# Both degree histograms of a graph network moved into one pass, as bf16 one-hots of digits

## The chip, the core and the metric

The kernel runs on one core of one Trainium2 chip. The metric is the device time of one execution in microseconds (us). The engines are PE (TensorE: matmuls, with weight loads listed as PEld), DVE (VectorE), ACT (ScalarE), POOL (GpSimd) and SP (SyncE, which here only starts transfers). PE writes its products to the accumulator memory PSUM; everything else works in the on-chip memory SBUF.

## The reference

Four residual graph layers over 6250 nodes of 256 features and 100000 edges, sorted by their destination. Cut to what matters:

```python
def hop(h, W, hop_logits, row, col, val):      # layer 0, row = src, col = dst
    w = softmax(hop_logits)
    h1 = segment_sum(val[:, None] * (h @ W)[col], row)
    h2 = segment_sum(val[:, None] * h1[col], row)
    return relu(w[0] * h1 + w[1] * h2 + h)

x = x + hop(relu(layernorm(x)), ...)
h = relu(layernorm(x))                         # layer 1: GraphSAGE, three rounds
deg = segment_sum(ones, dst); inv_deg = where(deg > 0, 1 / max(deg, 1), 0)
for l in range(3):
    agg = segment_sum(h[src], dst) * inv_deg[:, None]
    h = h @ W_self[l] + agg @ W_neigh[l] + bias[l]      # relu after l = 0, 1
x = x + h
# layer 2: dinv = where(degree of src > 0, rsqrt(it), 0), a convolution by dinv[src] * dinv[dst]
# layer 3: 16 relations, gated messages, segment_sum by dst, relu
```

So two degree vectors are needed: how often each node occurs in `src` (for `dinv`) and in `dst` (for `inv_deg`).

## The kernel before

Nodes lie in 49 tiles of 128. Edges lie in 782 chunks of 128, eight chunks to a chunk group (98 groups). There are seven passes over the edges, `sums(0)` to `sums(6)`. A step is one (chunk, node tile) pair; a pass has 832 steps in 104 groups of 8. In a step PE multiplies a one-hot matrix of 128 edges x 128 nodes with 128 gathered rows of 256 fp32 values into a slot of `ps_sum`, and DVE adds the slot to the accumulator tile of the node tile (`acc`; in pass 1 `keep`). Passes 0, 1 and 5 go by `src` (indices `S_idx`, keys `S_key`), passes 2, 3, 4 and 6 by `dst` (`D_idx`, `D_key`).

Who does what in passes 1 to 6, per chunk group or group of steps:

- POOL (L847) starts eight indirect gathers, one for each chunk, into one quarter of `ring`, which holds four chunk groups. It waits for `staged`.
- ACT (L630) copies the eight columns of indices to `stage`, once PE's `half_sums` say that the quarter of the ring is free. In passes 1 and 6 ACT also scales the gathered rows by the edge weight (L616, eight instructions a chunk group). In ACT's order the scaling of chunk group c-3 stands just in front of the staging of group c.
- PE (L1474) waits for `arrived` (rows there, scaled where that is done), for `hots` (one-hots) and for `added` (slot free again), and does two halves of four steps.
- DVE makes the one-hots of the next group (`hot`, L1088: an fp32 comparison of 128 x 1024 elements; the row of numbers 0 to 127, `iota_ps`, lies in PSUM) and adds the eight slots (L1172), each addition waiting for the one before.

The degrees are counted in passes 1 (by `src`) and 2 (by `dst`): L1471 puts in front of each step's product another one, of the same fp32 one-hot matrix with a column of ones `ones_f`, into a column of `ps_h`. Every fp32 product shows as two weight loads and two matmuls.

Stages over the 49 node tiles lie between the passes. In them each engine walks a list of named steps over the tiles, and the instructions of an engine keep that order. The hop stage `HOP` comes between passes 1 and 2. DVE's `resid` (L1210) there adds `keep`, clipped at 0, and a tile of x, which SP loads (L475) into one of two buffers `nx`; SP also stores the sum (L479) and the next table (L483); POOL clears `acc` for pass 2, tile by tile, after `resid`. `acc` itself is idle from the end of its store as a table (L466, which pass 1 gathers from) until that clearing.

Of the kernel before, what the change touches and what calls it, by code (L numbers as in the profile page):

```python
# [132 lines left out]
def gnn(nc, x, src, dst, edge_type, w0, w1, L0_w, L0_hop, L1_ws, L1_wn, L1_b, L2_w, L2_b, L3_w, L3_g, out):  # L133
    ctx = ExitStack()
    with ctx:  # L135
# [45 lines left out]
        ones_b = sb("ones_b", [P, 1], BF16)  # L181
        ones_f = sb("ones_f", [P, 1])
        zeros = sb("zeros", [P, D])
# [7 lines left out]
        part = sb("part", [P, 1])  # L191
        nx = [sb(f"nx{b}", [P, D]) for b in range(2)]
        ny = [sb(f"ny{b}", [P, D]) for b in range(2)]
        nh = [sb(f"nh{b}", [P, D]) for b in range(2)]
        nhT = [sb(f"nhT{b}", [P, 2, P]) for b in range(2)]
# [65 lines left out]
        hot_T = [ps_T, ps_h]  # L261
        degrees = ps_h[:, 0:TILES]
        two_banks = [ps_sum[:, 4 * b:4 * b + 4, :].rearrange("p a b -> p (a b)") for b in range(2)]
# [37 lines left out]
        hist_in = sem("hist_in")  # L301
        x_in = sem("x_rows_in")
        misc_act = sem("small_scalar")
        misc_dve = sem("small_vector")
# [10 lines left out]
        msgs_out = [sem(f"messages_out{j}") for j in range(4)]  # L315
        hop_table_out = sem("hop_table_out")


# [69 lines left out]
        def _(sp):  # L388
# [79 lines left out]

            sp.wait_ge(added, GROUP + 2 * STEPS)

            def load_x(t, i, b):
                n = rows_of(t)
                if not first(t):
                    sp.wait_ge(HOP.v.sem, HOP.v.at("resid", t - 2))
                sp.dma_start(nx[b][0:n, :], node_rows(x, t, n)).then_inc(HOP.load[b], 16)  # L475

# [4 lines left out]
            def put_table(t, i, b):  # L481
                sp.wait_ge(HOP.s.sem, HOP.s.at("table", t))
                sp.dma_start(node_rows(tables[2], t), nt[b][:, :]).then_inc(HOP.store[b], 16)  # L483
            walk_sp([("load", 3), ("x", 2), ("store", -2)], dict(load=load_x, x=put_x, store=put_table))

# [393 lines left out]
        def _(dve):  # L879
# [14 lines left out]
            dve.sem_inc(psem("x_clear"), 1)  # L894
            step(nc.vector.memset(ones_f[:, :], 1.0))
            step(nc.vector.memset(eps[:, :], LN_EPS))
# [13 lines left out]

            def digits(nodes, hi):
# [12 lines left out]
            dve.sem_inc(cells_out, 1)  # L924
            digits(D_idx[:, 0:COLS], src_hi)

# [224 lines left out]
            def sums(l, key, into=acc):  # L1151

                row = tile_row[1 if key is S_key else 0]

                def hot(g, k, used):
                    dve.wait_ge(half_sums, 2 * used)
                    if l == 0:
                        dve.wait_ge(keys_ready, g + 1)
                    compare(onehot[:, GROUP * k:GROUP * (k + 1), :], iota_ps, P, key[:, ds(GROUP * g, GROUP)]
                            ).then_inc(hots, 1)  # L1160

                def group(g, k, last):
                    if not last:
                        hot(g + 1, 1 - k, LAP + l * GROUPS + g)
                    dve.load(tiles_r, row[0:1, ds(GROUP * g, GROUP)])
                    for h in range(2):
                        dve.wait_ge(half_sums, 2 * (LAP + l * GROUPS + g) + h + 1)
                        for j in range(h * HALF, (h + 1) * HALF):
                            t = dve.snap(tiles_r[j], min_val=0, max_val=TILES - 1)
                            dve.wait_ge(added, GROUP + l * STEPS + GROUP * g + j)  # L1170
                            a = tile(into, t)
                            nc.vector.tensor_tensor(a, a, ps_sum[:, j:j + 1, :], ALU.add).then_inc(added, 1)  # L1172
                def pair(it, i, c):
                    group(2 * it, 0, False)
                    group(2 * it + 1, 1, isinstance(it, int) and it == GROUPS // 2 - 1)
                if l in (2, 3, 4):
                    S = {2: HOP, 3: SAGE1, 4: SAGE2}[l]
                    dve.wait_ge(S.s.sem, S.s.at("table", TILES - 1))
                if l == 6:
                    dve.wait_ge(CONV.s.sem, CONV.s.at("gate", TILES - 1))  # L1180
                if l > 1:
                    small(nc.vector.tensor_copy(iota_ps, iota[:, :]))
                hot(0, 0, LAP + l * GROUPS)
                if l in own_products:
                    Q = own_products[l]
                    walk_pairs(dve, pair, Q.v, dict(fetch=fetch(Q), self=own(Q, l - 2)))
                else:
                    walk_pairs(dve, pair)
# [6 lines left out]
            small(nc.vector.tensor_scalar(S_w[:, 0:COLS], S_w[:, 0:COLS], hop[:, 4:5], None, ALU.mult))  # L1195
            dve.sem_inc(psem("S_w"), 1)
            sums(1, S_key, keep)
            dve.wait_ge(added, GROUP + 2 * STEPS)
            small(nc.vector.tensor_copy(deg_src[:, :], degrees))
            dve.sem_inc(psem("degrees"), 1)  # L1200
            small(nc.vector.tensor_scalar(dinv[:, :], deg_src[:, :], 1.0, None, ALU.max))
            dve.sem_inc(psem("deg"), 1)


            def resid(t, i, b):
                if not first(t):
                    dve.wait_ge(x1_out[b], 16 * i)
                    dve.wait_ge(HOP.v.sem, HOP.v.at("norm", t - 2))
                dve.wait_ge(HOP.load[b], 16 * i + 16)
                nc.vector.scalar_tensor_tensor(wide(ny[b]), tile(keep, t), 0.0, wide(nx[b]), ALU.max, ALU.add  # L1210
                                               ).then_inc(HOP.v.sem, 1)
            walk(dve, HOP.v, dict(resid=resid, stats=stats(HOP, lambda t, b: ny[b][:, :]), moments=moments(HOP),
                                rstd=rstd(HOP), norm=norm(HOP, lambda t, b: ny[b][:, :], lambda b: nh[b][:, :],
# [7 lines left out]
            for l, S in ((3, SAGE1), (4, SAGE2)):  # L1221
                dve.wait_ge(added, GROUP + l * STEPS)
                if l == 3:
                    small(nc.vector.tensor_copy(dtmp[:, :], degrees))
                    dve.sem_inc(psem("degrees"), 1)
                    small(nc.vector.tensor_scalar(inv_deg[:, :], dtmp[:, :], 1.0, None, ALU.max))
                    small(nc.vector.reciprocal(inv_deg[:, :], inv_deg[:, :]))
                    small(nc.vector.scalar_tensor_tensor(inv_deg[:, :], dtmp[:, :], 0.5, inv_deg[:, :], ALU.is_gt,
                                                         ALU.mult))
                Q = own_products[l - 1]  # L1230
# [76 lines left out]
        def _(pe):  # L1307
# [136 lines left out]
            def sums(l):  # L1444
                n = 1 if l in (0, 1, 5) else 0
                if l in (1, 2):
                    nc.tensor.matmul(ps_h[:, 0:P], zeros[:, 0:P], zeros[:, 0:P], start=True, stop=False,
                                     skip_group_check=True).then_inc(psem("counts_clear"), 1)
                    pe.wait_ge(psem("counts_clear"), l)

                def pair(it, i, c, between=None):
                    for k in range(2 * c, 2 * c + 2):
# [3 lines left out]
                        pe.load(slots_r, slot_row[n][:, ds(GROUP * g, GROUP)])  # L1456
                        if l in (1, 2):
                            pe.load(row_tiles, tile_row[n][:, ds(GROUP * g, GROUP)])
                        need = pe.value_load(need_row[n][:, ds(GROUP * g + GROUP - 1, 1)], min_val=1,
# [5 lines left out]
                        for h in range(2):  # L1465
                            pe.wait_ge(hots, l * GROUPS + g + 1)
                            pe.wait_ge(added, l * STEPS + GROUP * g + HALF * (h + 1))
                            for j in range(h * HALF, (h + 1) * HALF):
                                if l in (1, 2):
# [6 lines left out]
                            ins.then_inc(half_sums, 1)  # L1476
                if l not in own_products:
                    walk_pairs(pe, pair)
# [13 lines left out]
            for l, (S, n) in enumerate(((HOP, 1), (SAGE1, 2), (SAGE2, 3))):  # L1492
# [8 lines left out]
                pe.wait_ge(added, GROUP + (l + 2) * STEPS)  # L1501
                if l < 2:
                    pe.wait_ge(psem("degrees"), l + 1)
                walk(pe, S.t, dict(prod=prod, hT=turn(S)))
# [69 lines left out]
```

## Time and profile before

| what | us |
|---|---|
| median of 3 runs (9276.94 to 9279.41) | 9278.51 |
| the profiled execution | 9279.92 |
| its span in the trace | 9278.2 |
| PE busy in the span | 6461.4 (70%) |
| POOL busy | 5362.6 (58%) |
| DVE busy | 4693.2 (51%) |
| ACT busy | 2175.6 (23%) |

Shares are means over stages with different limits. The 1.7 us between the profiled execution's time and its span lie outside the instructions. The mean clock granted to PE is 0.778 of full speed.

### The profile page before, as it was taken

What the parts mean: (1) busy time and instruction counts of PE and PEld (TensorE: products, weight loads), DVE (VectorE), ACT (ScalarE), POOL (GpSimd) and SP (SyncE); (2) the same over time, 40 slices, a digit from 0 to 9 for tenths busy, and PEclk for the clock granted to TensorE, in tenths of its full rate; (3) what the DMA queues carried; (4) which work ended last, traced back from release to release, by engine and by line L of the source; (5) the groups of instructions that cost most, each with busy time, mean ns of one, the idle gap of its engine ahead of it and who ended that gap; (6) DMA issues with size and microseconds to landing.
All of it is one profiled execution on the core that took longest, in us unless ns stands there. A gap on an engine that the chain in (4) does not pass through costs nothing. (4 is left out here: it accounts for less than half of the span.)

```text
span 9278.2 us, 127367 instructions
## 1 busy us (share of the span) xinstructions
PE 6461.4 (70%) x22741; PEld 4859.1 (52%) x22766; DVE 4693.2 (51%) x9834; ACT 2175.6 (23%) x5885; POOL 5362.6 (58%) x5953
## 2 busy tenths in 40 slices
PE   6666656778989788887565565562555689975565
PEld 4444434557777567776444454442444444444444
DVE  7656557743334445544454545456444433334444
ACT  2555543322222400002000020001000034433332
POOL 0577740056666277775777767774777710037776
PEclk9988889965555677777888888886777799987777
DMA  2222246532222333333333333333333334433333
GB/s 60 91 106 106 106 141 199 183 119 85 86 84 90 110 105 105 105 105 92 105 105 105 99 105 105 105 105 110 105 105 105 105 130 136 136 122 105 105 105 116
DMA packets 570254, 1019.51 MB, mean 110 GB/s; under 512 B 107013, under 2 KB 394428, under 8 KB 570164
## 3 DMA queue, kind: packets, MB, share of 16 engines
q0 software_dynamic: 263648, 723.34, 25.4%
q1 hardware_dynamic: 295332, 288.31, 9.5%
q10 hardware_dynamic: 11184, 6.83, 0.3%
q8 instruction: 35, 0.57, 0.0%
q14 instruction: 55, 0.45, 0.0%
HBM read 757.50 MB, written 260.58 MB: 110 GB/s over the span
## 5 line engine op out<-in xcount | busy, mean ns | idle before, releaser
L1474 PE MATMUL ps_sum<-ring,onehot 128*128 x11648 | 4413.0, 526 | 1978.8 <-SPq L415 1092.1
L847 POOL DMA_INDIRECT ring<-table,stage x3920 | 3712.4, 947 | 1463.3 <-issue 1159.5
L1474 PEld LDWEIGHTS ps_sum<-ring,onehot 128*128 128x128 f32 x11648 | 2812.1, 262 | 2623.5 <-issue 2242.6
L1172 DVE TENSOR_TENSOR acc<-acc,ps_sum 128x256 f32 x4992 | 2097.6, 420 | 2645.6 <-PE ps_sum L1474 2045.2
L1471 PEld LDWEIGHTS ps_h<-ones_f,onehot 128*128 128x128 f32 x3328 | 982.6, 298 | 569.7 <-issue 336.9
L819 POOL DMA_INDIRECT by_src<-ring,stage x784 | 761.9, 972 | 349.6 <-issue 237.7
L847 POOL DMA_INDIRECT ring<-rel_table,stage x784 | 742.2, 947 | 279.5 <-issue 233.1
L1471 PE MATMUL ps_h<-ones_f,onehot 128*128 128x1 f32 x3328 | 656.0, 266 | 291.1 <-ACT ring L616 126.5
L1172 DVE TENSOR_TENSOR keep<-keep,ps_sum 128x256 f32 x832 | 350.0, 421 | 743.2 <-PE ps_sum L1474 653.8
L630 ACT COPY stage<-D_idx 128x8 int32 (+1 forms) x294 | 57.2, 197 | 2834.7 <-PE ps_sum L1474 2833.1
L1373 PE MATMUL ps_sum<-ring,nhT 128*128 128x512 f32 x1568 | 711.3, 596 | 0.6
L862 POOL COPY acc<-zeros 128x256 f32 (+1 forms) x245 | 103.3, 423 | 1052.0 <-ACT nh L741 706.7
L1420 PE MATMUL ps_sum<-acc,keep 128*128 x1664 | 505.8, 458 | 278.8 <-DVE keep L1098 277.8
L1088 DVE TENSOR_TENSOR onehot<-ps_M,D_key 128x1024 f32<-128x1024 f32 x520 | 631.6, 1215 | 6.3 <-issue 5.7
L1113 DVE TENSOR_TENSOR ring<-ring,ps_sum 128x256 f32 x832 | 348.7, 419 | 397.1 <-ACT ring L648 278.6
L1420 PEld LDWEIGHTS ps_sum<-acc,keep 128*128 128x128 f32 x1664 | 358.7, 226 | 357.4 <-issue 303.4
L630 ACT COPY stage<-early 128x8 int32 (+1 forms) x196 | 38.2, 197 | 1770.9 <-PE ps_sum L1474 1742.8
L1373 PEld LDWEIGHTS ps_sum<-ring,nhT 128*128 128x128 f32 x1568 | 287.3, 191 | 288.7 <-issue 271.8
L1088 DVE TENSOR_TENSOR onehot<-ps_M,early 128x1024 f32<-128x1024 f32 x312 | 380.5, 1220 | 65.0 <-ACT early L693 44.9
L1373 PE MATMUL ps_M<-W,nhT 128*128 128x256 f32 x1372 | 400.7, 418 | 5.2 <-PEq L78 0.3
L616 ACT ACTIVATE ring<-ring,D_w 128x256 f32<-128x256 f32 x784 | 323.3, 494 | 224.2 <-DMA ring<-rel_table,stage 222.9
L831 POOL CAST early<-ring 128x8 f32 (+1 forms) x98 | 18.8, 192 | 560.7 <-DMA ring<-by_src 560.7
(180 smaller groups left out, 4069.1 us busy)
## 6 DMA issues: line engine op xcount, KB each, us to landing
ring<-by_src SPq DMA_DIRECT2D x98, 1056.0 KB, 5.2
rel_table<-onehot SPq DMA_DIRECT2D x392, 256.0 KB, 2.1
ring<-table,stage POOLq DMA_INDIRECT x3920
table<-nt SPq DMA_DIRECT2D x196, 128.0 KB, 1.7
by_src<-ring,stage POOLq DMA_INDIRECT x784, 2.4
ring<-rel_table,stage POOLq DMA_INDIRECT x784
hD<-nh SPq DMA_DIRECT2D x49, 128.0 KB, 1.7
keep<-hD SPq DMA_DIRECT2D x1, 6272.0 KB, 23.2
```

What stands on the lines that cost most here:

```text
L616: ins = nc.scalar.activation(ring[:, j, 0:D], ring[:, j, 0:D], ACT.Copy, scale=weight[:, ds(GROUP * LAP * i + j, 1)])
L630: nc.scalar.copy(stage[:, GROUP * k:GROUP * (k + 1)], table[:, ds(GROUP * LAP * i + GROUP * k, GROUP)]).then_inc(staged, 1)
L819: nc.gpsimd.indirect_dma_start(out=by_src, out_offset=bass.IndirectOffsetOnAxis(ap=stage[:, slot:slot + 1], axis=0), in_=ring[:, slot, :], ...
L847: nc.gpsimd.indirect_dma_start(out=ring[:, slot, 0:D], out_offset=None, in_=table, in_offset=bass.IndirectOffsetOnAxis(ap=stage[:, slot:sl ...
L862: nc.gpsimd.tensor_copy(acc[:, ds(t, 1), :], wide(zeros)).then_inc(S.p.sem, 1)
L1088: return nc.vector.tensor_tensor(to, index.rearrange("p (o e) -> p o e", o=1).to_broadcast([P, GROUP, n]), values.rearrange("p (j o) -> p ...
L1113: nc.vector.tensor_tensor(a, a, ps_sum[:, j:j + 1, :], ALU.add).then_inc(row_added, 1)
L1172: nc.vector.tensor_tensor(a, a, ps_sum[:, j:j + 1, :], ALU.add).then_inc(added, 1)
L1373: ins = nc.tensor.matmul(to, h[:, k, :], w(k), start=(k == 0), stop=(k == 1))
L1420: ins = nc.tensor.matmul(ps_sum[:, HALF * h + j:HALF * h + j + 1, :], turned_hot[:, h, j * P:(j + 1) * P], acc[:, ds(t, 1), :], start=True ...
L1471: nc.tensor.matmul(degrees[:, ds(t, 1)], onehot[:, GROUP * (k % 2) + j, :], ones_f[:, :], start=False, stop=False, skip_group_check=True)
L1474: ins = nc.tensor.matmul(ps_sum[:, j:j + 1, :], onehot[:, GROUP * (k % 2) + j, :], ring[:, ds(slot, 1), 0:D], start=True, stop=True)
```

## The change

Both histograms are made in pass 1. A node number is split into a high digit (number / 128: the tile, 0 to 48) and a low digit (number mod 128). In front of pass 1 DVE makes the two digits of `D_idx` and `S_idx` as bf16 (12 small instructions). In pass 1 DVE makes for each group of eight chunks, and for each of the two index lists, a one-hot of the low digit (128 x 8 x 128, bf16) and of the high digit (128 x 8 x 49, bf16); PE multiplies them, 16 bf16 products a group of 128 x 128 by 128 x 49, summing in `ps_h`. The fp32 counts (L1471) go from passes 1 and 2. The calculation of `inv_deg` moves from the end of pass 2 to the end of pass 1. The one-hots lie in the space of `nx`, `ny`, `nh`, which is idle then. For that x no longer comes through `nx` in the hop stage: SP loads all of x into `acc`, as soon as `acc` has been stored as a table and `S_w` is ready, and `resid` reads it there.

```diff
-        nx = [sb(f"nx{b}", [P, D]) for b in range(2)]
-        ny = [sb(f"ny{b}", [P, D]) for b in range(2)]
-        nh = [sb(f"nh{b}", [P, D]) for b in range(2)]
+        nodes = sb("nodes", [P, 8, D])
+        nx, ny, nh, nt = ([nodes[:, 2 * q + b, :] for b in range(2)] for q in range(4))
...
-        degrees = ps_h[:, 0:TILES]
+        degrees = [ps_h[:, 64 * v:64 * v + TILES] for v in range(2)]
...
-            sp.wait_ge(added, GROUP + 2 * STEPS)
-
-            def load_x(t, i, b):
-                n = rows_of(t)
-                if not first(t):
-                    sp.wait_ge(HOP.v.sem, HOP.v.at("resid", t - 2))
-                sp.dma_start(nx[b][0:n, :], node_rows(x, t, n)).then_inc(HOP.load[b], 16)
+            sp.wait_ge(hop_table_out, 16)
+            sp.wait_ge(psem("S_w"), 1)
+            for t in range(0, TILES, OUT_TILES):
+                whole = min(OUT_TILES, N // P - t)
+                sp.dma_start(acc[:, t:t + whole, :], x[t * P:(t + whole) * P, :].rearrange("(t p) d -> p t d", p=P)
+                             ).then_inc(hop_x_in, 16)
+            sp.dma_start(acc[0:LAST_ROWS, TILES - 1, :], x[(TILES - 1) * P:N, :]).then_inc(hop_x_in, 16)
...
-            walk_sp([("load", 3), ("x", 2), ("store", -2)], dict(load=load_x, x=put_x, store=put_table))
+            walk_sp([("x", 2), ("store", -2)], dict(x=put_x, store=put_table))
...
+                def count(g):
+                    if not (isinstance(g, int) and g < 1):
+                        dve.wait_ge(hist_used, g)
+                    for v in range(2):
+                        compare(hi_hot[:, v], iota_ps[:, 0:TILES], TILES, digits[v][0][:, ds(GROUP * g, GROUP)])
+                        ins = compare(lo_hot[:, v], iota_ps, P, digits[v][1][:, ds(GROUP * g, GROUP)])
+                    ins.then_inc(hist_hots, 1)
+
                 def group(g, k, last):
                     if not last:
                         hot(g + 1, 1 - k, LAP + l * GROUPS + g)
+                    if l == 1:
+                        count(g)
...
+            for v, index in enumerate((D_idx, S_idx)):
+                for q, (value, op) in enumerate(((7, ALU.logical_shift_right), (P - 1, ALU.bitwise_and))):
+                    small(nc.vector.memset(digits[v][q][:, COLS:STEPS], float(P)))
+                    small(nc.vector.tensor_scalar(digit_int, index[:, 0:COLS], value, None, op))
+                    small(nc.vector.tensor_copy(digits[v][q][:, 0:COLS], digit_int))
             sums(1, S_key, keep)
             dve.wait_ge(added, GROUP + 2 * STEPS)
-            small(nc.vector.tensor_copy(deg_src[:, :], degrees))
+            dve.wait_ge(hist_used, GROUPS)
+            small(nc.vector.tensor_copy(deg_src[:, :], degrees[0]))
+            small(nc.vector.tensor_copy(dtmp[:, :], degrees[1]))
             dve.sem_inc(psem("degrees"), 1)
+            small(nc.vector.tensor_scalar(inv_deg[:, :], dtmp[:, :], 1.0, None, ALU.max))
+            small(nc.vector.reciprocal(inv_deg[:, :], inv_deg[:, :]))
+            small(nc.vector.scalar_tensor_tensor(inv_deg[:, :], dtmp[:, :], 0.5, inv_deg[:, :], ALU.is_gt, ALU.mult))
...
-                dve.wait_ge(HOP.load[b], 16 * i + 16)
-                nc.vector.scalar_tensor_tensor(wide(ny[b]), tile(keep, t), 0.0, wide(nx[b]), ALU.max, ALU.add
+                nc.vector.scalar_tensor_tensor(wide(ny[b]), tile(keep, t), 0.0, tile(acc, t), ALU.max, ALU.add
                                                ).then_inc(HOP.v.sem, 1)
+            dve.wait_ge(hop_x_in, 16 * (TILES // OUT_TILES + 1))
...
-                                if l in (1, 2):
-                                    t = pe.snap(row_tiles[j], min_val=0, max_val=TILES - 1)
-                                    nc.tensor.matmul(degrees[:, ds(t, 1)], onehot[:, GROUP * (k % 2) + j, :], ones_f[:, :],
-                                                     start=False, stop=False, skip_group_check=True)
...
+                        if l == 1:
+                            pe.wait_ge(hist_hots, g + 1)
+                            for v in range(2):
+                                for j in range(GROUP):
+                                    ins = nc.tensor.matmul(degrees[v], lo_hot[:, v, j, :], hi_hot[:, v, j, :],
+                                                           start=False, stop=False, skip_group_check=True)
+                            ins.then_inc(hist_used, 1)
```

## Rows read from the trace of the kernel before

**Rows 1.** Busy time by window: window, its length, each engine's busy time (instructions), granted clock.
```profile
1926.00:3140.00 1214.00, 1076.23 (x3328) 909.76 (x3328) 467.86 (x934) 339.69 (x880) 742.14 (x784) 0.50 0.27 85
8258.00:9253.00 995.00, 589.03 (x1664) 447.54 (x1664) 469.19 (x937) 340.09 (x879) 742.21 (x784) 0.74 0.35 103
```
**Rows 2.** Waits of POOL in pass 1: who for whom, us in total, times, longest.
```profile
POOL ring L847 <- ACT stage L630: 191.4, 44, 5.7
```
**Rows 3.** Waits of POOL in pass 6 (from 8250).
```profile
POOL ring L847 <- ACT stage L630: 46.4, 19, 40.9
```
**Rows 4.** POOL's gathers in passes 1, 2, 3, 6: count, min/median/max ns, first and last start.
```profile
L847 POOL DMA_INDIRECT ring<-table,stage x784: 941/947/1007, 1926.6 to 3102.5; - x196
L847 POOL DMA_INDIRECT ring<-table,stage x784: 942/947/1008, 3256.5 to 4237.9; - x196
L847 POOL DMA_INDIRECT ring<-table,stage x784: 942/947/1067, 4335.0 to 5315.7; - x196
L847 POOL DMA_INDIRECT ring<-rel_table,stage x784: 942/947/974, 8258.6 to 9238.5; - x196
```
**Rows 5.** Timeline of pass 1: start, length, engine, line, operation, count [idle before <-releaser].
```profile
2506.03 0.20 ACT L630 COPY stage<-early 128x8 int32 x1 [11.06 <-PE ps_sum L1474]
2506.15 3.30 ACT L616 ACTIVATE ring<-ring,early 128x256 f32<-128x256 f32 x8
2507.01 0.95 POOL L847 DMA_INDIRECT ring<-table,stage  x1 [4.78 <-ACT stage L630]
2509.79 0.58 PE L1471 MATMUL ps_h<-ones_f,onehot 128*128 128x1 f32 x2 [3.88 <-ACT ring L616]
...
2512.79 1.20 PE L1474 MATMUL ps_sum<-ring,onehot 128*128 x2
...
2514.07 1.20 PE L1474 MATMUL ps_sum<-ring,onehot 128*128 x2
```
**Rows 6.** Timeline of pass 0, DVE's comparisons of consecutive groups.
```profile
1501.78 1.23 DVE L1088 TENSOR_TENSOR onehot<-ps_M,early 128x1024 f32<-128x1024 f32 x1
...
1507.20 1.22 DVE L1088 TENSOR_TENSOR onehot<-ps_M,early 128x1024 f32<-128x1024 f32 x1
...
1513.01 1.22 DVE L1088 TENSOR_TENSOR onehot<-ps_M,early 128x1024 f32<-128x1024 f32 x1 [0.32 <-issue]
```
**Rows 7.** Groups by line and shape, DVE: busy us, mean ns | idle before.
```profile
L1088 DVE TENSOR_TENSOR onehot<-ps_M,early 128x1024 f32<-128x1024 f32 x312 | 380.5, 1220 | 65.0 <-ACT early L693 44.9 <-issue 19.4 <-PE ps_sum L1474 0.3
L1098 DVE COPY keep<-ps_T 128x512 f32<-128x512 f32 x104 | 71.0, 683 | 0.0
L970 DVE TENSOR_SCALAR keep<-early,iota 128x784 bf16<-128x784 f32 x49 | 30.7, 629 | 6.8 <-DVE keep L980 0.3
```
**Rows 8.** Timeline of the sort, PE's bf16 products (granted clock 1.00).
```profile
52.44 0.33 PE L1327 MATMUL ps_h<-ones_b,keep 128*128 128x1 bf16 x7
```
**Rows 9.** Timeline of pass 6, one group of steps.
```profile
9014.69 6.44 PE L1474 MATMUL ps_sum<-ring,onehot 128*128 x16 [3.66 <-DVE onehot L1088]
```
**Rows 10.** Timeline of DVE at the ends of passes 1, 2 and 3.
```profile
3140.01 0.21 DVE L1199 COPY deg_src<-ps_h 128x49 f32<-128x49 f32 x1
...
4264.94 0.21 DVE L1224 COPY dtmp<-ps_h 128x49 f32<-128x49 f32 x1
...
4266.63 1.45 DVE L1236 SCALAR_TENSOR_TENSOR ny<-acc,inv_deg,keep 128x256 f32<-128x256 f32 x3
...
5326.65 1.45 DVE L1236 SCALAR_TENSOR_TENSOR ny<-acc,inv_deg,keep 128x256 f32<-128x256 f32 x3
```
**Rows 11.** The hop stage's additions of x: first and last start; what DVE waited for.
```profile
L1210 DVE SCALAR_TENSOR_TENSOR ny<-keep,nx x49: 394/425/426, 3142.0 to 3245.6; 128x256 f32<-128x256 f32 x49
...
  DMA nx<-in_x_dram: 35.6, 45
```
**Rows 12.** The first node stage's statistics, from the instructions on acc.
```profile
L1032 DVE BATCH_NORM_STATS2 st<-acc x49: 417/421/428, 183.9 to 270.2; 128x6 f32 x40, 128x6 f32<-128x256 f32 x9
```
**Rows 13.** Transfers: KB each, us from issue to landing.
```profile
keep<-hD SPq DMA_DIRECT2D x1, 6272.0 KB, 23.2
```

More of the change, by code:

```diff
@@ L181, in gnn @@
         ones_b = sb("ones_b", [P, 1], BF16)
-        ones_f = sb("ones_f", [P, 1])
+        digits = [[sb(f"digit{v}{q}", [P, STEPS], BF16) for q in range(2)] for v in range(2)]
         zeros = sb("zeros", [P, D])
@@ L191, in gnn @@
         part = sb("part", [P, 1])
-        nx = [sb(f"nx{b}", [P, D]) for b in range(2)]
-        ny = [sb(f"ny{b}", [P, D]) for b in range(2)]
-        nh = [sb(f"nh{b}", [P, D]) for b in range(2)]
+        nodes = sb("nodes", [P, 8, D])
+        nx, ny, nh, nt = ([nodes[:, 2 * q + b, :] for b in range(2)] for q in range(4))
+        hist_row = nodes[:, :, :].rearrange("p a b -> p (a b)")
+        lo_hot = hist_row[:, 0:GROUP * P].bitcast(BF16).rearrange("p (b j e) -> p b j e", b=2, e=P)
+        hi_hot = hist_row[:, GROUP * P:GROUP * (P + TILES)].bitcast(BF16).rearrange("p (b j e) -> p b j e", b=2, e=TILES)
+        digit_int = hist_row[:, 0:COLS].bitcast(I32)
         nhT = [sb(f"nhT{b}", [P, 2, P]) for b in range(2)]
@@ L302, in gnn @@
         x_in = sem("x_rows_in")
+        hist_hots, hist_used = sem("hist_onehots_ready"), sem("hist_onehots_used")
         misc_act = sem("small_scalar")
@@ L316, in gnn @@
         hop_table_out = sem("hop_table_out")
+        hop_x_in = sem("hop_x_rows_in")
         groups_of = [-(-(CHUNK_GROUPS - k) // LAP) for k in range(LAP)]
@@ L894, in _ @@
             dve.sem_inc(psem("x_clear"), 1)
-            step(nc.vector.memset(ones_f[:, :], 1.0))
             step(nc.vector.memset(eps[:, :], LN_EPS))
@@ L909, in small, with high_digits @@
                 dve.wait_ge(misc_dve, m[0])
-            def digits(nodes, hi):
+            def high_digits(nodes, hi):
                 small(nc.vector.tensor_scalar(hi.bitcast(I32), nodes, 7, None, ALU.logical_shift_right))
@@ L924, in _ @@
             dve.sem_inc(cells_out, 1)
-            digits(D_idx[:, 0:COLS], src_hi)
+            high_digits(D_idx[:, 0:COLS], src_hi)
             def find_steps(k):
@@ L1222, in _ @@
                 dve.wait_ge(added, GROUP + l * STEPS)
[L1223 to L1229, printed above, removed]
                 Q = own_products[l - 1]
@@ L1445, in sums @@
                 n = 1 if l in (0, 1, 5) else 0
-                if l in (1, 2):
+                if l == 1:
                     nc.tensor.matmul(ps_h[:, 0:P], zeros[:, 0:P], zeros[:, 0:P], start=True, stop=False,
                                      skip_group_check=True).then_inc(psem("counts_clear"), 1)
-                    pe.wait_ge(psem("counts_clear"), l)
+                    pe.wait_ge(psem("counts_clear"), 1)
                 def pair(it, i, c, between=None):
@@ L1456, in pair @@
                         pe.load(slots_r, slot_row[n][:, ds(GROUP * g, GROUP)])
-                        if l in (1, 2):
-                            pe.load(row_tiles, tile_row[n][:, ds(GROUP * g, GROUP)])
                         need = pe.value_load(need_row[n][:, ds(GROUP * g + GROUP - 1, 1)], min_val=1,
@@ L1468, in pair @@
                             for j in range(h * HALF, (h + 1) * HALF):
-                                if l in (1, 2):
-                                    t = pe.snap(row_tiles[j], min_val=0, max_val=TILES - 1)
-                                    nc.tensor.matmul(degrees[:, ds(t, 1)], onehot[:, GROUP * (k % 2) + j, :], ones_f[:, :],
-                                                     start=False, stop=False, skip_group_check=True)
                                 slot = pe.snap(slots_r[j], min_val=0, max_val=LAP * GROUP - 1)
@@ L1476, in pair @@
                             ins.then_inc(half_sums, 1)
+                        if l == 1:
+                            pe.wait_ge(hist_hots, g + 1)
[4 more added lines that the diff above has]
+                            ins.then_inc(hist_used, 1)
                 if l not in own_products:
@@ L1501, in _ @@
                 pe.wait_ge(added, GROUP + (l + 2) * STEPS)
-                if l < 2:
-                    pe.wait_ge(psem("degrees"), l + 1)
+                if l < 1:
+                    pe.wait_ge(psem("degrees"), 1)
                 walk(pe, S.t, dict(prod=prod, hT=turn(S)))
```

## The prediction

> **What bounds the kernel now.** I looked first at each pass by itself (busy time by window). In pass 1 PE is busy for 1076 of 1214 us, twice the instructions of pass 6 (3328 against 1664), at a granted clock of 0.50, that is 1.2 GHz throughout; pass 6, which also scales its rows by weights, takes 995 us [rows 1]. So these two passes are to be compared. The waits of POOL tell why they differ: in pass 1 its gathers waited 191.4 us for ACT's staging copy [rows 2]; in pass 6 46.4 us, of which 40.9 is one wait ahead of the pass, so 5.5 inside it [rows 3]. The starts of the gathers say the same: in passes 2, 3 and 6 the first and last of 784 lie 981.4, 980.7 and 979.9 us apart, 1.251 us each, which is POOL's own pace; in pass 1 1175.9 us [rows 4]. The timeline of pass 1 shows what POOL waits for. PE needs 1.28 us a step (2512.79 to 2514.07), 10.24 us a group; staging waits for PE's sums, scaling stands behind staging in ACT's order (3.30 us), and PE starts its next group 0.34 us after the scaling, 3.76 us after the staging copy [rows 5]. So pass 1 goes round a ring of PE, ACT and POOL, with PE as its longest part. Pass 2 carries the same counts and still runs at POOL's pace: the counts cost something there only after the last gather.
>
> **Pass 1, what goes.** The 832 fp32 counts go from PE. Pass 6 shows the group without them: 6.44 us in one of its slower examples [rows 9].
>
> **Pass 1, what comes on PE.** Sixteen bf16 products a group. The nearest row is the sort's: seven bf16 products on different weights in 0.33 us at clock 1.00 [rows 8], so 16 in 0.75; I double it for 1.2 GHz, 1.5. The upper bound is the price of the removed fp32 ones in a fresh start, 0.29 each [rows 5], 4.6 us a group. With 1.5 PE has 7.9 us a group, with 4.6 it has 11.0. I take 1.5, since the sort's row has the same type and the weights' full width.
>
> **Pass 1, what comes on DVE.** Four comparisons a group. The low digit's has the shape of the existing one, 128 x 1024 with a PSUM input: 1.22 us. The high digit's has 392 elements: from 512 elements at 0.683 and 1024 at 1.22 the slope is 1.05 ns, which gives 0.56 [rows 7]. Together 2 x (1.22 + 0.56) = 3.56 us. The bf16 output in L970 costs 0.629 for 784 elements; at that rate the four would take 2 x (0.82 + 0.31) = 2.3, the lower bound. I take 3.56, because L970 reads SBUF alone and the new ones read the row of numbers in PSUM. The Trainium skill, VectorE: DVE Perf Modes, section The perf-mode tier table, gives bf16 tensor_tensor in SBUF twice the rate and holds any PSUM operand at the single rate. The trace agrees as far as it goes: L1088 takes 1.22 and L970 0.629. By the double rate the four would take 1.8 us and DVE would be far from any bound; by the single rate it is close to one.
>
> What DVE does already in a group takes 5.42 us when nothing holds it (1501.78 to 1507.20 in pass 0), 5.81 in the next group, with a wait [rows 6]. So 5.42 + 3.56 = 8.98 us, at worst 5.81 + 3.56 + two new handshakes of 0.3 (the size of the idle in that row) = 9.97. POOL's pace is 979.9 / 104 = 9.42 a group. So POOL should set the pace, with DVE at 95% of it: that is the tightest number here. The new wait on `hist_used` should be met, since PE does its histogram while DVE still adds the last four slots and makes the next one-hot (1.22 us).
>
> **The ring.** 3.76 + 6.44 = 10.2 us in the worst alignment, against 8 x 1.251 = 10.0 for POOL. That looks too tight, but pass 6 has this same ring, the same scaling and the same sums, and lost 5.5 us [rows 3]. I put 10 us, for the histogram behind the sums and a busier DVE.
>
> **Pass 1, the sum.** First gather at 1926.6, as before, + 979.9 + 10 = 2916.5 for the last. Behind it pass 6 needs 14.5 us (9238.5 to 9253, where the window ends with the last addition [rows 1, 4]); two more groups of comparisons add 7.1: 2938.1. The load of x into `acc` starts with the gathers; a transfer of this size took 23.2 us [rows 13], so it delays the first rows by something between 0 and 20 us. Four chunk groups, 40 us, are gathered before POOL needs anything from PE, so most of this is covered: 3 us. End at 2941, where before it is 3140.0 [rows 10]: -199 us. The digits ahead of the pass (12 small instructions, at most some 7 us by the 0.629 us of L970 [rows 7]) lie under the first gathers and their scaling, and cost nothing; uncovered, 7 us.
>
> **Behind pass 1.** `inv_deg` moves here: from the copy at 4264.94 to the first addition at 4266.63 it takes 1.7 us [rows 10]. +1.7.
>
> **Hop stage.** The additions of x run from 3142.0 to 3245.6, 2.16 us a tile, and DVE waits 45 times, 35.6 us in all, for the load [rows 11]. SP loses one of three transfers per tile, 49 issues, and gets eight in pass 1, where its queue is empty. What is next late is the loop through DVE's statistics, ACT's root and ReLU and PE's transposes. The first node stage has that loop and its input in `acc`: 183.9 to 270.2, 1.80 us a tile [rows 12]. 48 x 0.36 = -17 us; between 0 (if SP's stores set the pace) and -35.6.
>
> **Pass 2.** Its gathers stay. Behind the last one it needs 4237.9 to 4266.63, 28.7 us; pass 3 needs 11.0 [rows 4, 10]. -17.8 us, the 1.7 above among them.
>
> **Sum.** -199 + 1.7 - 17 - 17.8 = -232. From the profiled execution's 9279.9 (span 9278.2 and 1.7 around it; the median is 1.4 lower): 9048; against the median **9047 us**.
>
> **Rivals.**
> - *DVE becomes the bound of pass 1.* For it: 8.98 against 9.42 leaves 5%, and each handshake counts. At 9.97 the pass takes 1037 instead of 979.9 us, +57, of which 17 are already in the sum as stalls and tail: 9087.
> - *The ring keeps its loss.* Before, PE's own 104 x 10.24 = 1065 became 1213 from the first gather on, 14% more. If two near-equal partners (POOL, DVE) lose as much, 979.9 becomes 1116 where I have 1014: 9149. Expensive bf16 products (11.0 us on PE) end in about the same place. Against it: pass 6.
> - *The rest gains less.* The x load delays pass 1 by its whole time or the hop stage gains nothing: +17 to +20, 9066.
> - *Slower.* The comparisons run at half the rate, because two-byte results are written, or reads of the PSUM row collide with PE's writes to `ps_sum`: 5.42 + 7.12 = 12.5 us a group, 1304 us plus 20 at the ends against 1014: 9357. It turns into a loss from about 11.8 us a group, (1014 + 232 - 20) / 104. Against it: L970 writes bf16 without such a price, and the present L1088 reads the same PSUM row while PE writes.
>
> **Chances.** Forecast 0.55, DVE as the bound 0.22, less from the rest 0.09, ring 0.10, slower 0.04. Anything within 0.2% (19 us, about what a measurement can tell from no change) would need 214 us of the gain to vanish: 0.01. The range takes in the forecast, its lower ends (no stalls -10, hop stage -18 more) and the first and third rivals: 9020 to 9110; it leaves out the ring's full loss and the slower case, 0.14.
>
> **What would show it.** Right: the gathers of pass 1 span 980 to 1000 us and wait under 30 for staging; DVE is busy for some 840 us in the pass (468 + 370) and PE for less than 800; the additions of x lie 1.8 us apart and wait for no transfer; the last gather of pass 2 is 11 us from the next stage. Wrong: gathers of pass 1 that still pause at staging while DVE has no idle time (first rival) or PE and DVE both have some (second); comparisons over 1.4 us for 1024 elements; bf16 products over 0.15 us from one to the next.

## The result, and the profile after

The changed kernel takes 9032.85 us (median of 4 runs, 9029.91 to 9033.95) against 9277.73 for the kernel before beside it (9262.84 to 9279.41): ratio 0.974, 95% interval 0.9728 to 0.9751. Forecast were 9047 us and a range of 9020 to 9110.

Below are the busy times by window of the changed kernel, in pass 1 and in pass 2 (columns as in [rows 1]).

```profile
1925.00:2925.00 1000.00, 607.88 (x3328) 483.92 (x3328) 797.68 (x1353) 342.44 (x880) 741.16 (x784) 0.79 0.36 109
3027.00:4019.00 992.00, 578.26 (x1860) 448.92 (x1860) 493.73 (x1033) 18.56 (x94) 740.99 (x783) 0.80 0.36 104
```

Pass 1 lasts 1000 us where it was 1214 [rows 1]. PE makes as many instructions as before (3328) and is busy for 608 us in place of 1076; the granted clock is 0.79 in place of 0.50. DVE has 330 us more.

The gathers of POOL in pass 1 with what they waited for, and in pass 2:

```profile
L852 POOL DMA_INDIRECT ring<-table,stage x784: 942/946/1004, 1925.0 to 2905.0; - x196
...
  ACT stage L635: 7.3, 24
...
L852 POOL DMA_INDIRECT ring<-table,stage x784: 942/946/1052, 3025.4 to 4006.3; - x196
```

The first and last gather of pass 1 lie 980.0 us apart (1175.9 before [rows 4]), POOL's own pace; the wait for staging is 7.3 us where it was 191.4 [rows 2].

PE's timeline in the same stretch, two groups:

```profile
2511.57 6.42 PE L1485 MATMUL ps_sum<-ring,onehot 128*128 x16 [3.30 <-ACT ring L621]
2517.83 0.58 PE L1492 MATMUL ps_h<-nodes 128*128 128x49 bf16 x16
2521.61 6.52 PE L1485 MATMUL ps_sum<-ring,onehot 128*128 x16 [3.21 <-DVE onehot L1092]
2527.97 0.57 PE L1492 MATMUL ps_h<-nodes 128*128 128x49 bf16 x16
```

The sums of a group take what pass 6 showed [rows 9]; the 16 products of both histograms take 0.57 us. DVE at the end of the pass, where nothing holds it any more:

```profile
2899.52 1.22 DVE L1092 TENSOR_TENSOR onehot<-ps_M,early 128x1024 f32<-128x1024 f32 x1
2900.66 3.29 DVE L1092 TENSOR_TENSOR nodes<-ps_M,digit 128x392 bf16<-128x392 f32 x4
2903.86 4.35 DVE L1186 TENSOR_TENSOR keep<-keep,ps_sum 128x256 f32 x8
2908.13 1.22 DVE L1092 TENSOR_TENSOR onehot<-ps_M,early 128x1024 f32<-128x1024 f32 x1
...
2924.72 0.21 DVE L1219 COPY deg_src<-ps_h 128x49 f32<-128x49 f32 x1
...
2926.06 0.21 DVE L1224 SCALAR_TENSOR_TENSOR inv_deg<-dtmp,inv_deg 128x49 f32<-128x49 f32 x1
...
4018.52 1.45 DVE L1253 SCALAR_TENSOR_TENSOR nodes<-acc,inv_deg,keep 128x256 f32<-128x256 f32 x3
```

From one one-hot to the next are 8.61 us (2899.52 to 2908.13), with four comparisons in 3.29. The pass ends with the copy at 2924.72, and the stage behind pass 2 begins at 4018.52. In the hop stage DVE waits for no transfer any more (35.6 us before [rows 11]). Its additions of x, with their first and last start:

```profile
L1233 DVE SCALAR_TENSOR_TENSOR nodes<-keep,acc x49: 392/425/427, 2927.1 to 3014.9; 128x256 f32 x40, 128x256 f32<-128x256 f32 x9
```

So much for the stages. The spans of the two profiled executions (9278.2 and 9028.1) differ by 250.1 us, and these parts hold 248.1 of it:

| part | before, us | after, us | difference | forecast |
|---|---|---|---|---|
| until the first gather of pass 1 | 1926.6 | 1925.0 | -1.6 | 0 |
| pass 1, first to last gather | 1175.9 | 980.0 | -195.9 | -186 (10 of stalls), +3 for the load of x |
| behind the last gather of pass 1 | 37.5 | 19.7 | -17.8 | -15.9 |
| copy of the degrees to first addition of x | 1.9 | 2.4 | +0.4 | +1.7 |
| additions of x, first to last | 103.6 | 87.8 | -15.8 | -17 |
| to the last gather of pass 2 | 992.3 | 991.4 | -0.9 | 0 |
| behind the last gather of pass 2 | 28.7 | 12.2 | -16.5 | -17.8 |

### The profile page after: what moved, and what is told of

The parts are those of the page before. It is cut to its first block and busy times, and to the rows that moved or that the text cites. A ratio compares the mean times of both kernels' runs of the same rounds, so it can differ in the third digit from the quotient of the medians.

```text
span 9028.1 us, 122770 instructions
## 1 busy us (share of the span) xinstructions
PE 5697.3 (63%) x21099; PEld 4139.9 (46%) x21100; DVE 5025.8 (56%) x10261; ACT 2174.0 (24%) x5885; POOL 5355.8 (59%) x5953
## 5 line engine op out<-in xcount | busy, mean ns | idle before, releaser
L1485 PE MATMUL ps_sum<-ring,onehot 128*128 x11648 | 3759.9, 491 | 2750.4 <-SPq L420 1422.1
L1485 PEld LDWEIGHTS ps_sum<-ring,onehot 128*128 128x128 f32 x11648 | 2858.7, 253 | 3621.2 <-issue 3072.6
L1186 DVE TENSOR_TENSOR keep<-keep,ps_sum 128x256 f32 x832 | 349.2, 420 | 195.9 <-PE ps_sum L1485 95.4
L621 ACT ACTIVATE ring<-ring,early 128x256 f32<-128x256 f32 x784 | 323.3, 494 | 230.5 <-DMA ring<-table,stage 229.8
L1390 PE MATMUL ps_M<-W,nhT 128*128 128x256 f32 x1372 | 373.4, 395 | 5.0 <-PEq L78 0.3
L1092 DVE TENSOR_TENSOR nodes<-ps_M,digit 128x392 bf16<-128x392 f32 (+1 forms) x416 | 342.0, 883 | 0.0
```

The lines of the kernel that those rows point to most:

```text
L621: ins = nc.scalar.activation(ring[:, j, 0:D], ring[:, j, 0:D], ACT.Copy, scale=weight[:, ds(GROUP * LAP * i + j, 1)])
L1092: return nc.vector.tensor_tensor(to, index.rearrange("p (o e) -> p o e", o=1).to_broadcast([P, GROUP, n]), values.rearrange("p (j o) -> p ...
L1390: ins = nc.tensor.matmul(to, h[:, k, :], w(k), start=(k == 0), stop=(k == 1))
```

## The experiments

"Pass 1" below is the time from its first gather to the copy of the degrees: 1213.4 us before, 999.7 after. A time without a number of runs is that of one run.

**The two parts alone.** First only x in `acc`, in the kernel before (its loads and one operand):

```diff
-                nc.vector.scalar_tensor_tensor(wide(ny[b]), tile(keep, t), 0.0, wide(nx[b]), ALU.max, ALU.add
+                nc.vector.scalar_tensor_tensor(wide(ny[b]), tile(keep, t), 0.0, tile(acc, t), ALU.max, ALU.add
```

> The kernel before, with x of the hop stage loaded into the accumulator tiles as in the change, the fp32 counts as they were. Theory (the parts add up): the additions of x fall from 2.16 to 1.83 us a tile, -16 us; the load of x makes the first rows of pass 1 some 3 us later, and since PE sets pass 1 here that is paid: -13 us in all, pass 1 about 1216 us from the first gather to the copy of the degrees. Rival (the hop stage got faster in the changed kernel because the histograms were gone): nothing gained.

9259.23 us (10 runs) against 9275.04 (13 runs), ratio 0.998, interval 0.9971 to 0.999: 16 us less, where the theory had 13. The additions of x take 88.9 us from first to last; pass 1 keeps its clock of 0.50 and takes 1217.0 us. Then the reverse, the histograms without x in `acc` (the same lines undone in the changed kernel):

> The changed kernel, with x loaded tile by tile in the hop stage as before (behind the last histogram product, whose space the buffers share). Theory: pass 1 stays at 1000 us from the first gather to the copy of the degrees, the hop stage is back at 2.16 us a tile: +16 to +18 us against the changed kernel, about 9050. Rival (the load of x at the start of pass 1 costs that pass something that is hidden in its end): less than +16, pass 1 shorter by 3 us or more.

9046.42 us (4 runs), ratio 0.9752 (0.9735 to 0.9768): 13.6 us more than the changed kernel. That is below the theory's 16 to 18, but these four runs alone lie 10 us apart. Pass 1 takes 1002.0, no shorter than with the load of x, against the rival: the load costs no time there. The two parts add up: 15.8 us alone and 228.6 alone, each against 9275.04, and 244.9 together.

**The changed kernel without histograms**, to see what they still cost (both degree counts are left out):

```diff
-                    if l == 1:
-                        count(g)
```

> The changed kernel without the one-hots of the digits and without the histogram products; it leaves out both degree counts, so every degree is 0. Theory (POOL sets pass 1, the histogram costs only its work behind the last gather): the gathers span 980 us as in the changed kernel, the work behind the last one falls from 20 to 12 to 15 us: -5 to -8 us. Rival (DVE at over 90% or the ring takes something all along the pass): the gathers span less than 975 us.

9023.41 us, 9 less than the changed kernel's median, and pass 1 995.5, of which 979.8 are the gathers. The histograms cost 4 us behind the last gather (15.7 in place of 19.7; the theory had 12 to 15) and none while POOL gathers; the rest of the 9 is little more than the spread of the changed kernel's runs (4 us). PE's sums by themselves run at a clock of 0.75.

**The fp32 counts put back into pass 1**, beside the histograms, into an unused column:

```diff
+                                if l == 1:
+                                    nc.tensor.matmul(ps_h[:, 120:121], onehot[:, GROUP * (k % 2) + j, :], ones_f[:, :],
+                                                     start=False, stop=False, skip_group_check=True)
```

> The changed kernel with the 832 fp32 products of one column put back into pass 1, into a column that nothing reads. Theory (the fp32 products made PE the bound of pass 1): PE has 10.2 + 0.6 us a group, the pass is back at 1210 to 1280 us, +210 to +280. Rival (not their number, but the clock of 1.2 GHz that went with them made pass 1 slow): if the other products keep the granted clock near 0.8, a group takes 6 to 8 us and the pass stays within 20 us of 1000.

9250.93 us, +218: the counts alone bring the loss back. By window, and PE's timeline:

```profile
1926.00:3148.00 1222.00, 1048.92 (x4992) 888.73 (x4992) 797.54 (x1352) 339.67 (x880) 740.88 (x784) 0.59 0.30 89
...
2512.64 0.42 PE L1487 MATMUL ps_h<-ones_f,onehot 128*128 128x1 f32 x2
2512.92 1.20 PE L1490 MATMUL ps_sum<-ring,onehot 128*128 x2
2513.92 0.42 PE L1487 MATMUL ps_h<-ones_f,onehot 128*128 128x1 f32 x2
```

The steps are again 1.28 us long, but the clock is down too, at 0.59. Of such a step the count takes 0.28 (2512.64 to 2512.92) and the sum 1.00, more than the 6.42 / 8 = 0.80 that it takes on average in the changed kernel. In the kernel before PE also read the node tile's number for each count; here the column is fixed, and the step is the same, so that read is not what the step is made of. Two causes are mixed here: more products, and a lower clock for all of them. The next three runs, all of them the kernel before with its fp32 counts, separate the two.

**Wider counts**: the count products 64 columns wide (ones, and 63 columns of zeros), in both passes.

```diff
-        ones_f = sb("ones_f", [P, 1])
+        ones_f = sb("ones_f", [P, 64])
...
-                                    nc.tensor.matmul(degrees[:, ds(t, 1)], onehot[:, GROUP * (k % 2) + j, :], ones_f[:, :],
+                                    nc.tensor.matmul(ps_h[:, ds(t, 64)], onehot[:, GROUP * (k % 2) + j, :], ones_f[:, :],
```

> The kernel before, with 64 columns instead of one in the fp32 count products (ones and 63 columns of zeros, which change nothing). Theory (the length of PE's work made pass 1 slow): 63 columns more cost some 0.2 us a step at 1.2 GHz, 12 us a group, and the pass grows from 1213 to 1300 to 1400 us. Rival (the granted clock of 0.50 in pass 1 came with products of one column and made it slow): the clock rises to 0.7 or more, a step falls to 0.75 us or less, 6 us a group, and the pass falls to about 1010 us at POOL's pace: -200 us with nothing else changed.

9070.25 us: my theory fell. With more work in each count the kernel lost 205.6 us (before beside it 9275.81). Window of pass 1 and PE's timeline:

```profile
1924.00:2944.60 1020.60, 720.61 (x3328) 612.93 (x3328) 466.96 (x934) 341.49 (x880) 740.86 (x784) 0.84 0.34 101
...
2515.13 0.53 PE L1472 MATMUL ps_h<-ones_f,onehot 128*128 128x64 f32 x2
2515.45 1.17 PE L1475 MATMUL ps_sum<-ring,onehot 128*128 x2
2516.41 0.53 PE L1472 MATMUL ps_h<-ones_f,onehot 128*128 128x64 f32 x2
...
2518.10 0.65 PE L1475 MATMUL ps_sum<-ring,onehot 128*128 x2
2518.59 0.33 PE L1472 MATMUL ps_h<-ones_f,onehot 128*128 128x64 f32 x2
2518.76 0.65 PE L1475 MATMUL ps_sum<-ring,onehot 128*128 x2
```

As many instructions as before, each count a wider one, at 0.84. Within one group the step is first 1.28 us (2515.13 to 2516.41) and then 0.66 (2518.10 to 2518.76): the two levels, 1.2 and 2.4 GHz. In the kernel before the clock was 0.50 throughout the pass [rows 1], and the step 1.28 [rows 5].

**More products, counts untouched.** That run changed the count itself. Here it stays one column wide, and behind each PE multiplies zeros into columns that nobody reads (not shown: one product ahead of the pass, which clears these columns):

```diff
+                                    nc.tensor.matmul(ps_h[:, 256:512], zeros[:, 0:P // 2].bitcast(BF16),
+                                                     zeros[:, 0:P].bitcast(BF16), start=False, stop=False,
+                                                     skip_group_check=True)
```

> The kernel before with its one-column fp32 counts as they were; behind each count of passes 1 and 2 PE makes one more product, of zeros in bf16 (128 x 256), into unused columns of the counts' PSUM tile: 8 a group, nothing of the output changes. Theory (what cost the time in pass 1 is the granted clock of 0.50, and it rises when PE works more densely, whatever the work is): the clock of pass 1 rises to 0.7 or more, the pass shrinks from 1213 to 1020 to 1060 us although PE does more, total 9070 to 9130. Rival (it is the shape of the count product itself that the 64 columns changed, or the length of PE's work): the clock stays at 0.50, each group gets longer by 8 products at 1.2 GHz, some 1.7 us, and the pass takes 1213 + 104 x 1.7 = about 1390 us, total about 9450.

9070.0 us, 204 us less than the kernel before (9273.84, 7 runs), with 832 more products in pass 1. Its window and a few steps:

```profile
1925.90:2946.00 1020.10, 734.04 (x4160) 627.64 (x4160) 467.65 (x935) 341.69 (x880) 741.70 (x784) 0.84 0.34 101
...
2513.91 0.42 PE L1473 MATMUL ps_h<-ones_f,onehot 128*128 128x1 f32 x2
2514.20 0.37 PE L1475 MATMUL ps_h<-zeros 128*128 128x256 bf16 x1
...
2515.22 0.42 PE L1473 MATMUL ps_h<-ones_f,onehot 128*128 128x1 f32 x2
...
2518.00 0.28 PE L1473 MATMUL ps_h<-ones_f,onehot 128*128 128x1 f32 x2
...
2518.68 0.28 PE L1473 MATMUL ps_h<-ones_f,onehot 128*128 128x1 f32 x2
```

The fp32 counts are all there, and the step is 1.31 us at one level and 0.68 at the other. What they cost the kernel before was the level. That step at 0.68 makes 5.4 us a group, counts and zeros included, against 10.24.

**Sixteen columns**, for what lies between:

> The kernel before with count products 16 columns wide (ones and 15 zero columns) where they had one and, in the earlier run, 64. Theory (the clock follows how much PE works): the granted clock of pass 1 lies between 0.50 and 0.84, and the pass between 1020 and 1213 us, total 9070 to 9270; a value in the middle would say that it follows by degrees. Rival (any width but one column frees the clock): as with 64 columns, 0.84, about 1015 us, total 9065.

9237.89 us, and 0.54 over pass 1. Stretches of 100 us in it:

```profile
2020.00:2120.00 100.00, 80.22 (x247) 66.47 (x246) 35.67 (x71) 26.90 (x70) 62.44 (x67) 0.50 0.29 87
2120.00:2220.00 100.00, 95.52 (x371) 81.47 (x369) 51.28 (x103) 37.30 (x97) 74.59 (x80) 0.65 0.35 103
2220.00:2320.00 100.00, 80.14 (x248) 66.48 (x246) 34.49 (x68) 25.35 (x66) 59.51 (x64) 0.50 0.27 82
```

The clock stays at 0.50 for long stretches and leaves it now and then; the gathers follow (64 to 80 in 100 us). So the theory's interval holds, near the end where the kernel before lies, and the rival fell.

**The simpler edit with x in `acc`** (64 columns, and the lines of the first experiment):

> The kernel before with two edits: count products 64 columns wide, and x of the hop stage in the accumulator tiles. No histogram out of digits. Theory (the two parts are independent): 9070 - 16 = 9054 us, that is some 21 us more than the changed kernel; pass 1 about 1020 us, hop stage 88 us. Rival (the load of x in pass 1 costs something once the pass is no longer held up by PE, or the higher clock of PE makes the hop stage's gain smaller): 9062 to 9075.

9049.34 us (4 runs), ratio 0.9761 (0.9745 to 0.9777), 5 us below the theory's sum. Pass 1 takes 1020.2. The changed kernel is 16.5 us faster in the medians and 20.5 us in pass 1, where its gathers wait 7.3 us for staging and these 28.9. The intervals of the two ratios just overlap, so the traces carry this more than the times.

**DVE's margin.** One more comparison of 128 x 1024 a group in the changed kernel, then all four twice, into tiles that are idle in the pass:

```diff
+                        if v == 0:
+                            compare(more_lo[v], iota_ps, P, digits[v][1][:, ds(GROUP * g, GROUP)])
```

> The changed kernel with one more comparison of 128 x 1024 a group on DVE, into a place that nothing reads: 1.14 us more from start to start. Theory (DVE's slack against POOL is 9.42 less 8.61 us a group): 9.75 us a group is over POOL's pace, 104 x 9.75 = 1014, and some 20 at the ends: the pass takes 1035 us, +35. Rival (near-equal partners lose as before, 14%): +100 and more. Rival (what counts is the pace of a chunk group, 10.0 us): only the end grows, +5 to +10.

> The changed kernel with all four comparisons of the histograms made twice, the second time into places that nothing reads: 8.61 + 3.2 = 11.8 us a group on DVE. Theory (DVE alone sets the pass from there on): 104 x 11.8 + 20 = 1250 us, +250, about the time before the change. Rival (the comparisons overlap with something that waits anyway): +150 or less.

9070.98 us with one more (+38), pass 1 1040.4; 9288.41 with four more (+256), pass 1 1253.2. The unhindered group of 8.61 us gives 9.83 us with one more (1.22) and 11.90 with four more (3.29), that is 1022 and 1238 us for 104 groups, and the end of the pass comes on top; without them it is 895, below POOL's 980. With 1.22 us more a group, beyond the margin of 0.8 (9.42 less 8.61), DVE has taken over as the bound; less than 1.22 was not run.

**The row of numbers in SBUF**, first as bf16, then as fp32, in place of PSUM:

```diff
-                        ins = compare(lo_hot[:, v], iota_ps, P, digits[v][1][:, ds(GROUP * g, GROUP)])
+                        ins = compare(lo_hot[:, v], iota_b[:, :], P, digits[v][1][:, ds(GROUP * g, GROUP)])
```

> The changed kernel with the row of numbers that the histograms compare with as bf16 in SBUF instead of fp32 in PSUM. By the tier table (two-byte data in SBUF at twice the rate): 0.6 to 0.7 us for 1024 elements instead of 1.22, 1.5 us less a group, the end of the pass shorter by 3 to 5 us, the gathers unchanged. Rival (an operand that is repeated, with no step along the row, keeps the single rate): 1.1 to 1.2 us and no change of time. A third way (two inputs from SBUF hold up POOL): gathers over 0.95 us each.

> The changed kernel, its four new comparisons reading the row of numbers as fp32 from SBUF in place of PSUM; the digits stay bf16. Theory (two SBUF inputs of a comparison hold up POOL's gathers, whatever the type of the row): POOL's gathers take 1.02 to 1.08 us on average in pass 1 as with the bf16 row, the pass takes 1060 to 1090 us, total 9090 to 9125. Rival (the slow gathers came with the bf16 row alone): gathers 0.947 us, the pass about 1000 us, total 9033.

9109.77 us with bf16 (+77) and 9118.38 with fp32 (+86); pass 1 1079.7 and 1083.0. With both rows a group's four comparisons take 3.31 us, so bf16 inputs gave no double rate. What got longer is POOL's gathers: 822.7 us (bf16) and 825.6 us (fp32) for 784, 1.05 us each in place of 0.946. Pass 1 by window, bf16 row and fp32 row (POOL is the fifth engine):

```profile
1923.00:3002.70 1079.70, 632.17 (x3328) 504.55 (x3328) 802.39 (x1353) 342.94 (x880) 822.70 (x784) 0.76 0.34 101
1925.00:3008.00 1083.00, 631.86 (x3328) 504.31 (x3328) 802.32 (x1352) 342.79 (x880) 825.55 (x784) 0.76 0.34 101
```

Timeline with the bf16 row:

```profile
2404.40 0.95 POOL L853 DMA_INDIRECT ring<-table,stage  x1 [0.30 <-issue]
2405.38 3.31 DVE L1093 TENSOR_TENSOR nodes<-iota_b,digit 128x392 bf16<-128x392 bf16 x4
2405.66 1.10 POOL L853 DMA_INDIRECT ring<-table,stage  x1 [0.30 <-issue]
2407.06 1.31 POOL L853 DMA_INDIRECT ring<-table,stage  x1 [0.30 <-issue]
2408.67 0.95 POOL L853 DMA_INDIRECT ring<-table,stage  x1 [0.30 <-issue]
```

and with the fp32 row:

```profile
2405.83 3.31 DVE L1092 TENSOR_TENSOR nodes<-iota,digit 128x392 bf16<-128x392 f32 x4
2406.66 1.68 POOL L852 DMA_INDIRECT ring<-table,stage  x1 [0.30 <-issue]
2408.65 1.31 POOL L852 DMA_INDIRECT ring<-table,stage  x1 [0.30 <-issue]
2410.26 0.95 POOL L852 DMA_INDIRECT ring<-table,stage  x1 [0.30 <-issue]
```

A gather that meets a comparison with two inputs in SBUF takes up to 1.98 us; one that meets the same comparison with its row in PSUM never took more than 1.00 in pass 1. The type of the row makes no difference. Of the expectations of the bf16 row the double rate failed, the single rate came true without the unchanged time that went with it, and the third way, slower gathers, happened; the theory of the fp32 row held. The Trainium skill, SBUF — State Buffer, section SBUF: two separate sides, describes this: VectorE and GpSimd share a pair of ports, and an operation of VectorE with two SBUF inputs takes it against one of GpSimd that reads SBUF. The trace agrees, 1.05 against 0.946 us.

## Why the prediction was right, and where its cause was not

**The number** was 14 us too high, inside the range, and the parts went where the sum had them (table above). **The step that failed** is in the first part: "So pass 1 goes round a ring of PE, ACT and POOL, with PE as its longest part", put down to twice the instructions. PE was the longest part, but mainly by the level that its clock stayed on: at the higher level a group of PE, counts and all, takes 5.4 us in place of 10.24. The prediction saw 0.50 and 0.74 [rows 1] and took them for a condition of the pass, not as what the change would move. Pass 1 in the runs that change PE's products:

| beside the sums, PE makes | granted clock | PE busy, us | pass 1, us |
|---|---|---|---|
| fp32 counts of one column (before) | 0.50 | 1076 | 1213 |
| the same, 16 columns | 0.54 | 1014 | 1172 |
| counts of one column and the histograms | 0.59 | 1049 | 1222 |
| nothing | 0.75 | 585 | 996 |
| the histograms (after) | 0.79 | 608 | 1000 |
| counts of 64 columns | 0.84 | 721 | 1020 |
| counts of one column and products of zeros | 0.84 | 734 | 1020 |

The two lowest lines keep every count and still gain 193 us of the change's 214. Of the last 20, most are longer waits of the gathers for staging (30 us in place of 7), with PE busy for over 100 us more; whether the counts or the added columns and products cause them was not separated. The sum came out right because its 6.44 us a group [rows 9] were taken from pass 6, where the clock is 0.74: the level was in the row, unnamed. So the number was right by the choice of that row and not by knowing the cause, which is luck.

What the counts' removal would give at the lower level, no run shows; it can only be worked out. With their 0.28 us off each step of 1.28 and the clock left alone, a group of PE is 8 x 1.00 + 0.88 = 8.9 us, and with the other 3.76 us of the ring 12.6, above the 10.0 that POOL needs. But that sum runs high: for the kernel before it gives 14.0, where 12.0 were measured (1175.9 / 98). So some of the loss would have stayed, and how much is open.

There was a sign of the clock's part in the trace before. Its pass 2 has the same counts, and its window reads:

```profile
3300.00:4200.00 900.00, 785.07 (x3233) 672.03 (x3231) 455.13 (x951) 17.78 (x90) 680.91 (x720) 0.73 0.36 105
```

The clock is 0.73 there. I wrote "Pass 2 carries the same counts and still runs at POOL's pace" and did not ask for its clock, nor for what else PE does in that pass: 196 instructions of node products, four for each node tile, stand between the groups. In this window, and then two windows at 0.50, the first behind the last node product of pass 2 (4192.7), the second in pass 1:

```profile
L1373 PE MATMUL ps_M<-W,nhT 128*128 128x256 f32 x192 | 73.6, 525 | 0.0
...
4201.00:4262.00 61.00, 61.00 (x192) 52.38 (x192) 24.72 (x51) 0.39 (x2) 28.68 (x31) 0.50 0.27 77
...
2120.00:2220.00 100.00, 100.00 (x315) 85.96 (x314) 42.45 (x85) 31.18 (x81) 65.72 (x71) 0.50 0.30 93
```

Once the node products are over, the counts and sums of pass 2 run at 0.50 to the end, as in pass 1. And in both windows PE makes its steps without a pause, 61 of 61 and 100 of 100 us: pauses between the groups are not what keeps its clock down there. The Trainium skill, TensorE: Matmul & The Clock Gate, section Part 1: The HAM clock gate (the "warmup" mystery), has the half rate as the state at rest, which work on the array ends. The traces agree in that more products raised the clock; they differ in that PE worked without a pause for 100 us and stayed at 0.50, and there the measurement decides: a busy PE in the profile doesn't say that the clock is up. What the chip measures to choose the level, these runs don't settle.

**Terms of the sum that were off.** "I put 10 us" for stalls in the ring: none were measured, the gathers lie 980.0 us apart. The bf16 products at 1.5 us a group, "I double it for 1.2 GHz": 0.57, or 0.88 at the low clock (fp32 counts put back). The load of x, "3 us": the first scaling comes 3.2 us later (16.1 us behind the first gather in place of 12.9), but the gathers ahead of it hide that. `inv_deg` 1.7: 0.4, since a wait of 1.39 us for x that stood in the same place went. The comparisons, 3.56 us forecast and 3.29 measured, and DVE's group, 8.98 and 8.61, were near. Hop stage (-17, measured -15.8) and the end of pass 2 (-17.8, measured -16.5) held, the first also alone (-16 in its own run).

**The rivals.** *DVE becomes the bound*: not at four comparisons, but with one more, and with four more, as those runs show. *The ring keeps its loss*: no, 7.3 us of waits. *The rest gains less*: no. *Slower*: a comparison that writes bf16 has the ordinary price. Eight of them make 11.9 us a group, and that kernel takes 9288 us against 9276, so the turning point was well placed ("from about 11.8 us a group"), as far as one run of each can tell. Of its second reason, reads of the PSUM row that collide with PE, nothing is seen: the four comparisons take 3.29 us with the row in PSUM and 3.31 with it in SBUF, and the row in PSUM is what keeps the gathers fast. On the double rate: the prediction weighed the Trainium skill, VectorE: DVE Perf Modes, section The perf-mode tier table, which gives a tensor_tensor with bf16 operands in SBUF twice the rate. These comparisons did not get it: 3.31 us with bf16 and with fp32 alike. In them a row and a digit are each read as a repeated one, of which the table says nothing, so this speaks for such operands only. And L970, which the prediction set beside the table, is an operation with one tensor input: its 0.629 us say nothing of a tensor_tensor.

## What to carry to other kernels

When a stage is bound by TensorE, read its granted clock beside its busy time: here PE was busy for 100 of 100 us at half the clock. Compare with a stage that makes the same products, and look at what else TensorE does there: counts and sums ran at 0.73 with node products among them and at 0.50 without. Raising the level was worth some 190 us, with every product that was blamed still there. A cheap probe is to give TensorE more to do (wider or idle products): if the stage gets faster, it was the clock. If it doesn't, little is shown: 16 columns gained 36 us, and the 16 products of the histograms beside the counts gained nothing in pass 1. And before an operand moves from PSUM to SBUF, look at who else uses VectorE's and GpSimd's way into SBUF at that time.

## What was unexpected of the hardware

- 832 products of zeros in pass 1, and as many in pass 2, made the kernel 204 us faster: the clock of pass 1 went from 0.50 to 0.84, and its steps, where the level is the higher, are 0.68 us long in place of 1.28.
- Counts and sums of 128 x 128 fp32 one-hots kept PE busy without a pause for 100 us, and the granted clock stayed at 0.50; in the other pass it was 0.73 while node products came between them and 0.50 after the last of these.
- With counts of 16 columns the clock of one pass went back and forth between stretches at 0.50 and at 0.65.
- Sixteen bf16 products with as many loads of weights take 0.57 us at the higher clock, 0.88 at the lower.
- Comparisons with both inputs in SBUF lengthen POOL's gathers from 0.946 to 1.05 us on average, 1.98 at most, and the kernel by 77 to 86 us; the comparisons themselves take the same time.
